# Three normalisations, the results' loads and the last additions in halves of four tiles, and one projection moved around the last batch's values

### What is the reference?

```python
x = x + _L0_xattn_ref(ctx_1024, ctx_1024, _layernorm(x), ...)   # softmax(q k^T) v over all 6404 rows
x = x + _L0_ffn_ref(_layernorm(x), ...)                         # top 2 of 8 experts, capacity 320, gelu
x = x + _L1_xattn_ref(ctx_1024, ctx_1024, _layernorm(x), ...)   # 16 heads, 5 interpolated samples near each token
x = x + _L1_ffn_ref(_layernorm(x), ...)                         # top 2 of 8 experts, silu(x W1) * (x W2), then W3

def _layernorm(x, axis=-1, eps=1e-05):
    m = jnp.mean(x, axis=axis, keepdims=True)
    v = jnp.var(x, axis=axis, keepdims=True)
    return (x - m) / jnp.sqrt(v + eps)
```

### What was edited?

Normalisations 1, 2 and 3 go in halves: variances, square roots, normalised rows, transposes, copies and logits of four tiles each. For normalisation 1 the first half stands ahead of the second half's residual; for normalisation 3 it stands at the end of the batches (`early_half`), ahead of the joins of tiles 4 to 7. Both results' loads become two of four tiles. For normalisation 2 VectorE adds a half, takes its statistics and variances, and normalises the first half after the second half's additions. TensorE's projection of tile 6 moves from behind the values of batch 14 to both sides of those of batch 15, and tile 7's output goes to another bank. Two buffers (`xg1`, `w3s`) change their places in memory.

```diff
-            sp.dma_start(ypair[:].rearrange("p a i d -> p a (i d)"), ytab.rearrange("(a p i) d -> p a (i d)", a=2, p=P)).then_inc(in_y, 16)
+            for h in range(NH):
+                ts = slice(NTH * h, NTH * (h + 1))
+                sp.dma_start(ypair[:, :, ts, :], ytab.rearrange("(a p i) d -> p a i d", a=2, p=P)[:, :, ts, :]).then_inc(in_y[h], 16)
...
+        def norm_piece(n, h):
+            return NH * (n - 1) + h + 1, slice(NTH * h, NTH * (h + 1))
...
-            def layernorm(n):
-                act.wait_ge(s_var, n + 1)
-                act.activation(sd[:], mv[:, :, 1], ACT.Sqrt).then_inc(s_sd, 1)
-
-            def turned(n):
-                for h in range(NH):
+            def deviations(k, ts):
+                act.wait_ge(s_var, k + 1)
+                act.activation(sd[:, ts], mv[:, ts, 1], ACT.Sqrt).then_inc(s_sd, 1)
+
+            def turned(n, halves=range(NH)):
+                for h in halves:
                     act.wait_ge(s_xnT, NH * n + h + 1)
                     act.copy(lnT[:, h * HALF:(h + 1) * HALF], ps[:, h, :]).then_inc(s_lnT, 1)
...
+            deviations(*norm_piece(1, 0))
             attention_out(1)
...
-            layernorm(1)
-            turned(1)
+            turned(1, [0])
+            deviations(*norm_piece(1, 1))
+            turned(1, [1])
...
-            layernorm(2)
-            turned(2)
+            deviations(*norm_piece(2, 0))
             for h in range(NH):
+                turned(2, [h])
+                if h == 0:
+                    deviations(*norm_piece(2, 1))
                 act.wait_ge(s_qp, h + 1)
...
+                deviations(*norm_piece(3, 0))
                 keep_values(NBATCH - 1)
...
-            layernorm(3)
-            turned(3)
+            turned(3, [0])
+            deviations(*norm_piece(3, 1))
+            turned(3, [1])
...
+            def variances(ts):
+                for i in range(ts.start, ts.stop):
+                    last = dve.bn_aggr(mv[:, i, :], stats[:, i, :])
+                link(last)
+                dve.tensor_scalar(mv[:, ts, 1], mv[:, ts, 1], EPS, None, ALU.add).then_inc(s_var, 1)
+
+            def normalized(k, ts, to=xn):
+                dve.wait_ge(s_sd, k + 1)
+                link(dve.reciprocal(rstd[:, ts], sd[:, ts]))
+                for i in range(ts.start, ts.stop):
+                    dve.tensor_scalar(to[:, i, 0:D], xres[:, i, :], mv[:, i, 0:1], rstd[:, i:i + 1], ALU.subtract,
+                                      ALU.mult).then_inc(s_xn, 1)
...
                 if j == TAIL_AT + 7:
                     dve.wait_ge(s_x1, NTH)
                     link(statistics(xres, range(NTH)))
+                    variances(slice(0, NTH))
                 if j >= 1:
                     add_sums(j - 1)
+            dve.wait_ge(s_pv, NJ)
+            normalized(*norm_piece(1, 0), rows)
             first_residual(1)
...
-            layernorm(1, xres, NTH, rows)
+            link(statistics(xres, range(NTH, TT)))
+            variances(slice(NTH, TT))
+            normalized(*norm_piece(1, 1), rows)
...
-            dve.wait_ge(in_y, 16)
             for h in range(NH):
                 ts = slice(NTH * h, NTH * (h + 1))
+                dve.wait_ge(in_y[h], 16)
                 link(dve.tensor_tensor(xres[:, ts, :], xres[:, ts, :], ypair[:, 0, ts, :], ALU.add))
                 dve.tensor_tensor(xres[:, ts, :], xres[:, ts, :], ypair[:, 1, ts, :], ALU.add).then_inc(s_x, 1)
+                if h == 1:
+                    normalized(*norm_piece(2, 0))
                 dve.wait_ge(s_x, h + 1)
-                last = statistics(xres, range(NTH * h, NTH * (h + 1)))
-            link(last)
-            layernorm(2, xres, TT)
+                link(statistics(xres, range(NTH * h, NTH * (h + 1))))
+                variances(ts)
+            normalized(*norm_piece(2, 1))
...
+                early_half(nlink)
...
-            layernorm(3, xres, TT, rows1[:, 0, :, :])
+            variances(slice(NTH, TT))
+            normalized(*norm_piece(3, 1), rows1[:, 0, :, :])
...
-            dve.wait_ge(in_y, 32)
             for h in range(NH):
                 ts = slice(NTH * h, NTH * (h + 1))
+                dve.wait_ge(in_y[h], 32)
...
-            turn(1, rows)
-            logits(0, la("wr0T"))
+            pe.wait_ge(s_ph, NJ)
+            turn(1, rows, [0])
+            pe.wait_ge(s_x1, NTH + 1)
+            logits(0, la("wr0T"), 0)
+            pe.wait_ge(s_x1, TT)
+            turn(1, rows, [1])
+            logits(0, la("wr0T"), 1)
...
-            turn(2)
             for h in range(NH):
+                turn(2, xn, [h])
                 pe.wait_ge(s_lnT, 2 * NH + h + 1)
                 pe.matmul(ps[:, 2 + h, :], la("wqT"), lnT[:, h * HALF:(h + 1) * HALF], start=True, stop=True).then_inc(s_qp, 1)
-            for i in range(TT):
-                pe.wait_ge(s_qps, i // 4 + 1)
...
+                pe.wait_ge(s_qps, h + 1)
+                for i in range(NTH * h, NTH * (h + 1)):
+                    last = pe.matmul(ps[:, h, (i % 4) * HK:(i % 4 + 1) * HK], qpT[:, i * P:(i + 1) * P], la("woffT"),
+                                     start=True, stop=True)
+                last.then_inc(s_off, 1)
...
+                    if g == NBATCH - 1:
+                        near_tile(TT - 2, range(2))
                     values(g)
-                    if g >= 2 and g % 2 == 0:
+                    if g >= 2 and g % 2 == 0 and g < NBATCH - 2:
                         near_tile(g // 2 - 1)
+                near_tile(TT - 2, range(2, H // SEG))
                 pe.wait_ge(s_prod, NBATCH)
                 near_tile(TT - 1)
...
-            turn(3, rows1[:, 0, :, :])
-            logits(1, la("wr1"))
+            for h in range(NH):
+                turn(3, rows1[:, 0, :, :], [h])
+                logits(1, la("wr1"), h)
```

More of the change, by code:

```diff
@@ L208, in xattn_ffn_kernel @@
             w2s = se("w2s", [P, E, F], F32R)
-            w3s = se("w3s", [P, E, FC, 2, D], F32R)
-            xg1 = se("xg1", [P, NB, ROW1])
             yrow1 = se("yrow1", [P, NB, D])
+            se("beside_general", [P, 208])
             with ExitStack() as sending:
@@ L216, in xattn_ffn_kernel @@
                 cumx1 = sending.enter_context(nc.sbuf_tensor("cumx1", [P, TT, E], F32))
+            xg1 = se("xg1", [P, NB, ROW1])
+            w3s = se("w3s", [P, E, FC, 2, D], F32R)
             x1h, x1l = se("x1h", [P, 3, P], F32R), se("x1l", [P, 3, P], F32R)
@@ L339, in xattn_ffn_kernel @@
         s_blank, s_init, s_slot, s_sent, s_ysent = (sem(n) for n in ("blank", "tables_set", "slots", "rows_sent", "results_sent"))
-        in_xg, in_y = [sem("in_xg0"), sem("in_xg1")], sem("in_y")
+        in_xg, in_y = [sem("in_xg0"), sem("in_xg1")], [sem("in_y0"), sem("in_y1")]
         s_xgT, s_xgh, s_xgl, s_yT, s_yr, s_yg = (sem(n) for n in ("xgT", "xgh", "xgl", "yT", "yr", "yg"))
@@ L368, in out_piece @@
             a, b = OUT_CUT[n:n + 2]
-            return ps[:, [3, 3, 0][n], 0:(b - a) * D].rearrange("p (i d) -> p i d", i=b - a)
+            return ps[:, [3, 3, 1][n], 0:(b - a) * D].rearrange("p (i d) -> p i d", i=b - a)
         SPLIT1 = [(w1_1, w1s, w1_1l), (w2_1, w2s, w2_1l)]
         SPARSE0 = [(w1_0, w1h, w1_0l), (w2_0, w2h, w2_0l)]
+        def norm_piece(n, h):
+            return NH * (n - 1) + h + 1, slice(NTH * h, NTH * (h + 1))
         def raw_bank(h, r):
@@ L505, in _ @@
             sp.wait_ge(s_ysent, 16 * (E * NSC + NB))
-            sp.dma_start(ypair1[:].rearrange("p a i d -> p a (i d)"), ytab1.rearrange("(a p i) d -> p a (i d)", a=2, p=P)).then_inc(in_y, 16)
+            for h in range(NH):
+                ts = slice(NTH * h, NTH * (h + 1))
+                sp.dma_start(ypair1[:, :, ts, :], ytab1.rearrange("(a p i) d -> p a i d", a=2, p=P)[:, :, ts, :]).then_inc(in_y[h], 16)
             for h in range(NH):
@@ L674, in _ @@
             act.dma_start(early[:], early_in).then_inc(in_early, 16)
-            def layernorm(n):
-                act.wait_ge(s_var, n + 1)
-                act.activation(sd[:], mv[:, :, 1], ACT.Sqrt).then_inc(s_sd, 1)
-            def turned(n):
-                for h in range(NH):
+            def deviations(k, ts):
[3 more added lines that the diff above has]
+                for h in halves:
                     act.wait_ge(s_xnT, NH * n + h + 1)
                     act.copy(lnT[:, h * HALF:(h + 1) * HALF], ps[:, h, :]).then_inc(s_lnT, 1)
-            layernorm(0)
+            deviations(0, slice(0, TT))
             act.wait_ge(s_fold, 1)
@@ L953, in statistics @@
                 return last
-            def layernorm(n, src, done=0, to=xn):
-                if done < TT:
-                    link(statistics(src, range(done, TT)))
-                for i in range(TT):
+            def variances(ts):
+                for i in range(ts.start, ts.stop):
                     last = dve.bn_aggr(mv[:, i, :], stats[:, i, :])
                 link(last)
[L962 to L966, removed]
```

(47 more changed lines are left out.)

### What does the profiler show before the change?

One profiled execution on the slowest core, in us unless ns is written; L12 is line 12 of the kernel. 1 busy time (PEld: TensorE's weight loads), 2 busy tenths in 40 slices (PEclk: granted clock), 3 DMA queues, 4 the chain that ended last, 5 costly groups with the idle time before them and its releaser, 6 DMA issues.

```text
span 632.5 us, 11166 instructions
## 1 busy us (share of the span) xinstructions
PE 421.3 (67%) x3838; PEld 340.9 (54%) x3838; DVE 448.6 (71%) x865; ACT 301.1 (48%) x637; POOL 349.3 (55%) x246
## 2 busy tenths in 40 slices
PE   5768999999999950089504123767765501999990
PEld 3436888877688640079503022656654401888880
DVE  3797999978999858069635569999996670555552
ACT  3705655576677625056406385667212521455540
POOL 3696776787699805506721278887791064132231
PEclk9987999999999955589857555555555555999995
DMA  8915500000000120160165520111110012200003
GB/s 334 290 62 166 127 2 1 1 2 1 1 1 2 45 90 28 51 209 19 35 226 126 27 47 15 30 31 41 31 37 9 3 34 68 70 16 17 20 12 100
DMA packets 55802, 38.33 MB, mean 61 GB/s; under 512 B 24759, under 2 KB 46737, under 8 KB 55358
## 3 DMA queue, kind: packets, MB, share of 16 engines
q1 hardware_dynamic: 53070, 32.90, 18.9%
q0 software_dynamic: 2528, 3.95, 2.0%
q10 hardware_dynamic: 144, 0.72, 0.3%
HBM read 28.16 MB, written 10.51 MB: 61 GB/s over the span
## 4 chain that ended last, share of the span: by engine, by line
PE 47%; DVE 26%; POOL 9%; issue 8%; DMA 5%; ACT 4%; SPq 1%; POOLq 0%; DVEq 0%; ACTq 0%
PE ps L1597 10%; PE ps L1598 10%; PE ps L1599 9%; DVE att L1362 4%; DVE mx L989 4%; POOL steps L654 4%; PE ps L1780 3%; DVE ps L1374 3%; PE ps L1626 2%; POOL block_rows L537 2%; PE ps L1758 2%; POOL chosen_rows L525 2%; PE ps L1767 2%; PE ps L1580 1%; DVE steps L1399 1%
## 5 line engine op out<-in xcount | busy, mean ns | idle before, releaser
L626 POOL TENSOR_TENSOR pTl<-pT,pTh 128x512 fp32r<-128x512 f32 (+1 forms) x102 | 130.7, 1295 | 38.4 <-ACT pTh L745 22.4
L744 ACT ACTIVATE pT<-ps 128x512 f32<-128x512 f32 (+1 forms) x102 | 61.2, 600 | 59.1 <-DVE ps L1049 56.0
L654 POOL TENSOR_TENSOR steps<-hat,aseg 128x2080 f32<-128x2080 f32 x15 | 68.8, 4606 | 2.3 <-DVE att L1362 2.3
L1061 DVE TENSOR_TENSOR ps<-ps,pT 128x512 f32<-128x512 f32 x100 | 69.0, 690 | 0.4
L989 DVE TENSOR_REDUCE mx<-ps 128x1 f32<-128x512 f32 (+2 forms) x64 | 60.6, 970 | 10.7 <-PE ps L1626 10.7
L745 ACT ACTIVATE pTh<-ps 128x512 fp32r<-128x512 f32 (+1 forms) x102 | 61.1, 599 | 0.0
L544 POOL DMA_INDIRECT block_results<-yrow,xg x23 | 22.4, 974 | 68.3 <-DVE yrow L1225 65.5
L1049 DVE TENSOR_TENSOR ps<-ps,nmB 128x512 f32<-128x512 f32 x76 | 52.8, 695 | 9.7 <-PE ps L1599 6.4
L1597 PE MATMUL ps<-pTl,ctxNh 128*128 128x512 f32 (+1 forms) x102 | 40.8, 400 | 2.5 <-POOL pTl L626 2.5
L1597 PE MATMUL ps<-qTl,ctxTh 128*128 128x512 f32 (+1 forms) x102 | 41.5, 407 | 0.7 <-ACT pTh L745 0.7
L575 POOL DMA_INDIRECT expert_rows<-yrow,xg x24 | 24.9, 1037 | 30.0 <-DVE yrow L1239 21.6
(11 more groups left out here) (283 smaller groups left out, 1182.1 us busy)
## 6 DMA issues: line engine op xcount, KB each, us to landing
w<-in_w SPq DMA_DIRECT2D x3, 2048.0 KB, 9.4
vwin<-window_values SPq DMA_DIRECT2D x128, 26.0 KB
ctxT<-in_ctxT SPq DMA_DIRECT2D x3, 1024.0 KB, 9.5
block_rows<-blank SPq DMA_DIRECT2D x1, 1495.0 KB, 14.3
chosen_rows<-blank SPq DMA_DIRECT2D x1, 1440.0 KB, 6.5
xg<-chosen_rows SPq DMA_DIRECT2D x8, 144.0 KB, 2.2
expert_rows<-blank SPq DMA_DIRECT2D x1, 1024.0 KB, 9.5
ypair<-expert_rows SPq DMA_DIRECT2D x1, 1024.0 KB, 4.9
```

Source lines behind the costliest of these rows:

```text
L626: pool.tensor_tensor(pTl[0:n, j % NPB, :], pT[0:n, j % NPB, :], pTh[0:n, j % NPB, :].bitcast(F32), ALU.subtract).then_inc(s_pl, 1)
L654: pool.tensor_tensor(*weighted(g), ALU.mult).then_inc(s_hw, 1)
L744: act.activation(pT[0:n, j % NPB, :], ps[0:n, j % 3, :], ACT.Exp).then_inc(s_p, 1)
L1061: dve.tensor_tensor(ps[0:n, 4 + h, :], ps[0:n, 4 + h, :], pT[0:n, j % NPB, :], ALU.add).then_inc(s_sum, 1)
```

### How fast was the old version?

| what | us |
|---|---|
| median of three runs (lowest, highest) | 635.18 (634.38, 636.25) |
| the profiled execution | 634.66 |
| its span in the profile | 632.5 |
| PE busy | 421.3 (67%) |
| DVE busy | 448.6 (71%) |
| ACT busy | 301.1 (48%) |
| POOL busy | 349.3 (55%) |

### What was predicted before the run?

No engine's throughput binds at the changed places, only steps on the chain of waits: 2.5 + 3.7 + 1.3 + 1.2 = 8.7 us, less half a microsecond for added VectorE instructions, gives 627.0 us; range 623.0 to 631.0 us.

### Did it help?

The edit saved 0.84% of the run time.

The changed kernel takes 629.12 us, the median of four executions (628.65 to 630.62), where the kernel before took 635.05 us beside it: a ratio of 0.9916 with a 95% interval of 0.9895 to 0.9937, 5.9 us less. The profiled execution's span is 626.7 us.

The account below looks back on a forecast made before the run.

Parts of the forecast that it names:

- the four places: Both ends of the first and second attention's chains: first attention's end 2.5 us, second's start 3.7, its end 1.3, kernel's end 1.2.
- End of the first attention: Eight transposes, 2.18 us, and copies and gate logits, 3.31 us: about half of both leaves the chain, 2.5 us.
- The half microsecond set aside for VectorE's additional instructions: Half a microsecond given up for added instructions on VectorE ahead of the first attention's end.
- Start of the second attention: From the results' load on, the first half's positions start about 4.0 us earlier; 3.7 us taken.
- The load: Second attention's start: of the 4.93 us results' load of 1 MB, half lands 1.3 us sooner.
- VectorE's share: Second attention's start: second half's statistics, 0.88 us, and most of its additions go behind first half's normalisation, 1.6 us less.
- four of the eight transposes go, 1.1 us: Second attention's start: four of the eight transposes (2.27 us) leave the chain, 1.1 us.
- The small transfers behind the positions: Second attention's start: positions release them about 4.0 us earlier; 3.7 taken, as weight loads share the queue.
- End of the second attention: Tile 6's projection gives 1.0 us; the later transposes, with the first half's logits between them, give 0.3 us.
- Tile 6: Second attention's end: its projection, 2.16 us, goes into PE's gaps around the values; about half comes back, 1.0 us.
- The end: Last results' load of 4.86 us, halved, lets the first additions start 1.2 us sooner.
- The other side that the prediction named: In one expert stage TensorE's clock rises some 16 us later, half of that lost; time near 635 us; slower 0.03.

### Why the prediction came out as it did

The forecast was 627.0 us, 8.2 us less than before; measured are 629.12 us, 5.9 us less. That is inside the stated range of 623.0 to 631.0 us, and the direction and the four places were right. The largest shortfall, 1.6 us, is at the second attention's start, and the step that failed is there; another 0.7 us is missing at its end, to a pause.

**The main cause of the gain** is that steps of one half left the chain of waits. The two results' loads give 1.07 and 1.15 us; with both in one piece again the kernel took 632.12 us, 3.0 us more, with loads of 4.9 and 4.8 us where the halves take 3.9 and 3.7. Normalisation 1 in halves gives 2.0 us behind the residual, VectorE's part of normalisation 2 gives 1.6 us, and tile 6's projection moved gives 1.5 us ahead of tile 7. Of these 7.3 us 2.4 us are lost again: 0.5 us on VectorE in the first attention, 1.0 us at the second attention's start and 0.9 us behind tile 7. The other 0.9 us of the 5.9 us between the two profiled executions is the sum of small gains and losses in stretches that differ by as much between kernels with the same code there.

**End of the first attention, forecast 2.5 us, measured 2.0 us**, from the second residual to the router. The forecast took half of transposes and logits; but a copy of 0.59 us now stands alone between them, and the logits of one half take 1.86 us, so they gave 1.7 us; the other 0.3 us is VectorE's shorter aggregation ahead of them. The half microsecond set aside for VectorE's additional instructions was right: from the first shift of scores to the last it takes 162.12 us where it took 161.65, and 161.64 us with normalisation 1 in one piece again. Another 0.42 us was lost in the profiled execution: the projection ahead of the residual takes 1.80 us where it took 1.39, as it starts 0.5 us later and TensorE's clock fell at the same moment. That is chance. In three other kernels with the same code there the clock fell later and the projection takes 1.01 us, and with normalisation 1 in one piece again it takes 1.73 us, though it starts as early as before (222.80 and 222.76 us).

**Start of the second attention, forecast 3.7 us, measured 2.1 us.** The load came near (1.3 forecast, 1.07 measured). VectorE's share came out in size (1.6 forecast, 1.56 measured) but in part by luck: the second half's statistics left the chain as forecast, 0.9 us, but its two additions, of which most was to leave too, stayed with 0.60 and 0.69 us, since the first half is normalised only behind them. In their place half of the aggregation (0.3 us), the wait for ScalarE's roots (0.2 us) and half of the reciprocals (0.1 us) left it, which weren't named. The failed step is "four of the eight transposes go, 1.1 us": from the first normalised row to the first positions TensorE's and ScalarE's stretch became 0.96 us longer instead, 7.21 us where it was 6.25. The forecast carried over the lengths of an unbroken run. Before, TensorE went from transposes to projection to offsets without a pause, the clock rose to 2.4 GHz on the way, and the first half's offsets took 1.05 us. In halves each piece waits 0.7 to 0.8 us for ScalarE, the granted clock stayed at 1.2 GHz, and the offsets took 2.01 us. With extra matmuls in these pauses the clock was 2.4 GHz, projection and offsets took 1.14 and 1.13 us, and the positions started 9.71 us after the load where they had started 11.59 us after it. That is 1.9 us, more than the whole shortfall of this place; the stretch was then 5.32 us, 0.93 us less than before and near the forecast 1.1 us. The Trainium skill says in "TensorE: Matmul & The Clock Gate", Part 1, that "the default state is throttled, and activity releases the throttle"; the unbroken work agrees, with a granted share of 0.86 over its second part, while the broken work, active as well, stayed at 0.50. The small transfers behind the positions, feared to collide with the weights' loads at a cost of 0.3 us, took 0.4 us less instead; as this stretch takes 14.34 to 14.87 us in the changed kernel and the six made from it, and 14.81 us before, that can be chance.

**End of the second attention, forecast 1.3 us, measured 0.6 us.** Tile 6 was undersized, 1.0 us forecast and 1.5 measured; with it back behind batch 14, batch 14's transposes to the end of tile 7 took 11.06 us instead of 9.56. Behind tile 7 0.9 us was lost, where 0.3 us was to be gained: TensorE paused for 1.10 us, waiting for nothing that the profile shows, and the first half's logits, 1.85 us, then stood ahead of the second half's transposes. The pause is what the prediction didn't have. In two kernels without it, at the same clock, one with tile 6 back and one with extra matmuls in the second attention's start, the way from tile 7 to the second router took 8.03 and 7.77 us, where it was 8.21 before and 9.12 with the pause: the 0.3 us was there, and about 1.2 us hung on the pause. What causes the pause is not shown.

**The end, forecast 1.2 us, measured 1.15 us**, held.

**Not forecast:** 0.6 us in the last expert layer, where the granted clock rose sooner behind the stage's first transpose. That is luck of the profiled execution: from the second router to the last load it took 121.63 us, where the six other kernels with the same code there took 122.29 to 123.07 us and the kernel before 122.25 us. The other side that the prediction named, a later rise of the clock, showed on a small scale in the first expert layer: with both loads in one piece again the clock rose 5.3 us later behind the router's start than in the changed kernel, and the layer took 2.3 us longer. No run here had a rise 16 us later.

### What carries over to other kernels?

Halving a chain of steps over several engines takes about half of each engine's step off the chain, but the pieces are not half as long: what one engine did in an unbroken run, at a clock that rose during it, it may do in pieces at the lower clock. Ahead of such a change, read the granted clock of the stretch and not only the lengths of its rows, and where an engine is idle anyway, useless work in its pauses can take more off the chain than it adds; here the positions came 1.9 us earlier with it, though the kernel's time didn't show how much of that was left at the end. A step taken off the chain is counted at the next step that joins, not where it stood: tile 6's 1.5 us were 0.4 us at the router, since a pause of 1.1 us stood in between. And one trace per kernel is not enough for a difference of some tenths: measure the same stretch in every kernel that shares its code, from an event near by, before giving it to the change.

### What did the runs show of the hardware?

- In the changed kernel TensorE worked from 328 to 339 us in pieces of 1.1 to 2.1 us, most with pauses of 0.7 to 0.8 us between them, and the granted clock was 1.2 GHz throughout. The kernel before did its part of that work without a pause, and the clock rose to 2.4 GHz within it.
- Leaving the branch with the 16 batches, TensorE paused for 1.07 to 1.19 us in the changed kernel and in those with loads, normalisation 1 or normalisation 2 in one piece, and not at all in the two with extra matmuls and the one with tile 6 back. In the four, a load of 16 KB of instructions (queue q8) had started 1.6 us ahead of the end of tile 7's projection and landed 1.43 to 1.47 us before TensorE went on; in the three without the pause that load had started 2.5 to 3.4 us ahead of that end. So the pause goes with a late load of instructions; whether it is the cause stays open, and wasn't tried.
- A table load of ScalarE, 1.28 us, can fall on either side of a wait: the two kernels with normalisation 1 or 2 put back in one piece, in a form with one root of eight tiles and two counts of its semaphore, had it behind the wait for the variances and on the chain; in the kernel before and the changed one it ran ahead of that wait.
